# A graph layer with one tile of four split instead of two, seven input slots, and stores shared by two queues

**Profiler page.** One profiled execution on the slowest core, in us unless ns is written; L12 is line 12 of the kernel. 1 busy time (PEld: TensorE's weight loads), 2 busy tenths in 40 slices (PEclk: granted clock), 3 DMA queues, 4 the chain that ended last, 5 costly groups with the idle time before them and its releaser, 6 DMA issues.

```text
span 1001.4 us, 10085 instructions
## 1 busy us (share of the span) xinstructions
PE 896.8 (90%) x3072; PEld 545.5 (54%) x3072; DVE 797.9 (80%) x1472; ACT 388.0 (39%) x682; POOL 618.0 (62%) x514
## 2 busy tenths in 40 slices
PE   6949999999999999989999999799997999798740
PEld 5814444666665666556665656466664666465430
DVE  4799997579796889597996989497967889389656
ACT  5951411344333543244344433253324434252322
POOL 5100022777885789487967878487957887477410
PEclk9969999999999999999999999899998999899975
DMA  9969999999999999999999999999999999999100
GB/s 207 205 162 330 282 334 320 308 313 345 322 328 285 328 336 336 307 284 337 328 335 295 333 346 331 263 312 330 319 321 260 327 322 325 271 270 245 42 11 11
DMA packets 297285, 282.02 MB, mean 282 GB/s; under 512 B 9872, under 2 KB 297232, under 8 KB 297232
## 3 DMA queue, kind: packets, MB, share of 16 engines
q10 hardware_dynamic: 152336, 141.38, 50.8%
q1 hardware_dynamic: 144896, 140.00, 50.2%
HBM read 277.15 MB, written 4.19 MB: 281 GB/s over the span
## 4 chain that ended last, share of the span: by engine, by line
PE 63%; DVE 16%; ACTq 9%; ACT 6%; POOL 2%; issue 2%; DMA 1%; DVEq 0%; POOLq 0%
PE psum L843 35%; PE psum L855 8%; PE psum L856 8%; PE psum L857 8%; DVE a_in L328 7%; ACTq L679 4%; ACTq L263 3%; ACT y L707 2%; PE psum L901 2%; POOL a_low L784 2%; ACTq L712 2%; ACT a_high L599 2%; DMA x_all<-x 1%; DVE L L418 1%; PE psum L880 1%
## 5 line engine op out<-in xcount | busy, mean ns | idle before, releaser
L784 POOL TENSOR_TENSOR a_low<-a_in,a_high 128x512 fp32r<-128x512 f32 x448 | 558.0, 1280 | 200.7 <-ACT a_high L599 199.8
L328 DVE STREAM_TRANSPOSE a_in<-a_in 128x2048 f32<-128x2048 f32 x256 | 570.7, 2281 | 8.5 <-DMA a_in<-adj 7.2
L843 PE MATMUL psum<-a_in,L 128*128 128x512 f32 x1152 | 539.9, 600 | 18.5 <-DVE L L418 14.5
L599 ACT ACTIVATE a_high<-a_in 128x1024 fp32r<-128x1024 f32 x224 | 234.7, 1059 | 390.1 <-issue 161.2
L843 PEld LDWEIGHTS psum<-a_in,L 128*128 128x128 f32 x1152 | 220.4, 193 | 211.1 <-issue 173.1
L855 PE MATMUL psum<-a_high,L_high 128*128 128x512 f32 x448 | 264.2, 590 | 37.1 <-POOL a_low L784 37.1
L856 PE MATMUL psum<-a_low,L_high 128*128 128x512 f32 x448 | 180.9, 404 | 0.0
L857 PE MATMUL psum<-a_high,L_low 128*128 128x512 f32 x448 | 179.7, 401 | 0.0
L855 PEld LDWEIGHTS psum<-a_high,L_high 128*128 128x128 f32 x448 | 85.7, 191 | 110.8 <-issue 100.0
L856 PEld LDWEIGHTS psum<-a_low,L_high 128*128 128x128 f32 x448 | 86.2, 192 | 60.0 <-issue 49.5
L857 PEld LDWEIGHTS psum<-a_high,L_low 128*128 128x128 f32 x448 | 85.7, 191 | 20.7
(11 more groups left out here) (197 smaller groups left out, 518.6 us busy)
## 6 DMA issues: line engine op xcount, KB each, us to landing
a_in<-adj SPq DMA_DIRECT2D x260, 512.0 KB, 9.9
a_in<-adj ACTq DMA_DIRECT2D x252, 512.0 KB, 12.4
x_rows<-x ACTq DMA_DIRECT2D x32, 128.0 KB, 11.8
x_all<-x SPq DMA_DIRECT2D x28, 128.0 KB, 5.2
out<-y ACTq DMA_DIRECT2D x28, 128.0 KB, 7.3
x_all<-x ACTq DMA_DIRECT2D x4, 128.0 KB, 6.4
out<-y ACTq DMA_DIRECT2D x8, 64.0 KB, 1.8
w_embed<-embed ACTq DMA_DIRECT2D x1, 64.0 KB, 2.6
```

The source lines that it names most:

```text
L328: v.transpose(unit, unit).then_inc(unit_turned, 1)
L599: a.activation(a_high[:, h % HIGH_SLOTS, :, :].rearrange("p i (g r) -> p g i r", r=R), a_in[slot][:, :, columns_of(at)].rearrange("p g (i ...
L784: last = g_e.tensor_tensor(a_low[slot][:, :, columns], a_in[slot][:, :, columns], rounded.bitcast(F32), ALU.subtract)
L843: last = t_e.matmul(bank, L[:, UNIT_TILES * w + i, :], a_in[slot][:, :, at + R * i:at + R * (i + 1)], start=begins and i == (SPLIT_TILES i ...
```

**Timings so far.**

| what | value |
|---|---|
| median of 3 runs | 995.13 us (993.33 to 995.71) |
| the profiled execution | 1003.18 us, span 1001.4 us |
| PE busy | 896.8 us, 90% |
| VectorE busy | 797.9 us, 80% |
| GpSimd busy | 618.0 us, 62% |
| ScalarE busy | 388.0 us, 39% |
| mean granted TensorE clock | 0.956 |
| mean DMA rate | 282 GB/s |
| chain that ended last | PE 63%, DVE 16%, ScalarE's DMA issues (ACTq) 9%, ACT 6%, POOL 2%, issue 2%, DMA 1% |

**Computes.**

```python
def _norm(v):          return jnp.maximum(jnp.linalg.norm(v, axis=-1, keepdims=True), EPS)
def log_map_zero(y):   n = _norm(y); return jnp.arctanh(jnp.clip(n, 0.0, MAX_TANH)) * y / n
def exp_map_zero(v):   n = _norm(v); return jnp.tanh(n) * v / n
def h_mul(x, W):       return exp_map_zero(log_map_zero(x) @ W)
# h_add(x, b): (c_x * x + c_b * b), with c_x and c_b made of x.x, x.b and b.b per row

h = h_add(h_mul(x, embed), embed_bias[None, :])
neigh = exp_map_zero(adj @ log_map_zero(h))                 # adj is 8192 x 8192 f32, 268 MB
out = h_add(h_mul(jnp.concatenate((x, neigh), axis=1), layer), layer_bias[None, :])
return _layernorm(x + out, axis=-1)                         # x and out are 8192 x 128 f32
```

**Change tried.** Of a unit's four tiles one is split instead of two (SPLIT_TILES); there are seven slots `a_in` instead of six. ScalarE scales the rows of a pair two tiles at a time, at four hooks in four units, where it scaled eight in one; it no longer issues all four quadrants of the stores and of the loads of `x_rows`: SyncE does quadrants 0 and 1 between its loads of adj, ScalarE 2 and 3. In ScalarE's loop the rounding for a later unit stands before the hooks of the unit, not behind. Hooks of the chains are at other units. At the end ScalarE lifts the last block before it scales and stores the block before. SyncE now waits for all stores.

```diff
@@ -35,13 +35,13 @@
 PART = ALL_TILES // PARTS
 PART_UNITS = PERIOD // PARTS
 X_PARTS = 8
-IN_SLOTS = 6
-
-
-SPLIT_TILES = 2
+IN_SLOTS = 7
+
+
+SPLIT_TILES = 1
 HIGH_SLOTS = 4
 HIGH_AHEAD = 3
-HIGH_L_AT = 14
+HIGH_L_AT = 20
 LOW_L_FIRST = 12
 X_SLOTS = (IN_SLOTS - 2, IN_SLOTS)
 JUNK_SLOT = IN_SLOTS - 3
@@ -58,18 +58,22 @@
 
 
 AHEAD = 2 * PERIOD
-FIRST_EVEN, EVEN_PE, EVEN_ACT, LOAD_X = 30, 17, 16, 6
+FIRST_EVEN, EVEN_PE, EVEN_ACT = 30, 17, 16
+STORED = 2
 PAIR_PE = dict(project=1)
-PAIR_ACT = dict(lift=0, v_tanh=7, squares=12, log=17, tanh=22, store=AHEAD + 4)
-PAIR_DVE = dict(sums=6, y=11, log_argument=16, m_norm=21, coefs=26, residual=AHEAD, variance=AHEAD + 1,
-                shift=AHEAD + 2)
-PAIR_POOL = dict(rest=28)
-SHORT_ACT = dict(lift=0, v_tanh=7, squares=10, log=13, tanh=16, store=26)
-SHORT_DVE = dict(sums=6, y=10, log_argument=13, m_norm=16, coefs=19, residual=23, variance=24, shift=25)
-SHORT_POOL = dict(rest=21)
-LAST_X = 24
-LAST_ACT = dict(v_tanh=22, squares=25, log=27, tanh=29, store=31)
-LAST_DVE = dict(sums=21, y=24, log_argument=27, m_norm=29, coefs=31, residual=31, variance=31, shift=31)
+PAIR_ACT = dict(lift=0, v_tanh=4, squares=9, log=14, tanh=19,
+                store_0=AHEAD + 5, store_1=AHEAD + 6, store_2=AHEAD + 7, store_3=AHEAD + 8)
+PAIR_DVE = dict(sums=6, y=11, log_argument=16, m_norm=21, coefs=26, residual=AHEAD + 1, variance=AHEAD + 2,
+                shift=AHEAD + 3)
+PAIR_POOL = dict(rest=26)
+SHORT_ACT = dict(lift=0, v_tanh=4, squares=7, log=10, tanh=13, store_0=21, store_1=22, store_2=23, store_3=24)
+SHORT_DVE = dict(sums=6, y=9, log_argument=12, m_norm=15, coefs=18, residual=21, variance=22, shift=23)
+SHORT_POOL = dict(rest=19)
+LAST_ACT = dict(v_tanh=20, squares=23, log=26, tanh=28)
+LAST_DVE = dict(sums=22, y=25, log_argument=28, m_norm=30, coefs=31, residual=31, variance=31, shift=31)
+
+LOAD_X, STORE = 7, 10
+LOAD_X_ACT, STORE_ACT, LAST_X, SHORT_STORE = 4, 10, 25, 27
 
 
 class Numbers:
@@ -262,6 +266,18 @@
             for q in quads:
                 eng.dma_start(a_in[slot][R * q:R * (q + 1), :, :], adj_v[m, j, k, q]).then_inc(step_landed[slot], DMA)
 
+        def load_x(eng, f, quads):
+            wait(eng, res_made, f)
+            for q in quads:
+                eng.dma_start(x_rows[R * q:R * (q + 1), :, :], x_v[f, q]).then_inc(x_landed, DMA)
+
+        def store(eng, c, quads):
+            tiles = tiles_of(c)
+            eng.wait_ge(out_made, c + 1)
+            for q in quads:
+                eng.dma_start(out_v[tiles.start // V_TILES, q, :, tiles.start % V_TILES::tiles.step, :],
+                              y[R * q:R * (q + 1), of(tiles), :]).then_inc(stored, DMA)
+
         def load_x_part(eng, n, quads):
             for f in range(PAIRS // X_PARTS * n, PAIRS // X_PARTS * (n + 1)):
                 for q in quads:
@@ -314,8 +330,16 @@
                     if m == 0 and s == X_SLOTS[0]:
                         sp.wait_ge(x_turned, PERIOD)
                         sp.wait_ge(x_squared, PERIOD)
+                    if m > 0 and s == LOAD_X:
+                        load_x(sp, m - 1, QUADS_OF_SP)
+                    if m > 1 and s == STORE:
+                        store(sp, m - 2, QUADS_OF_SP)
                     wait(sp, unit_multiplied, PAIR_UNITS * m + 2 * (s - IN_SLOTS) + 2)
                     load_adj(sp, m, s, range(QUADS) if m == 0 and s < FILLED_BY_SP else QUADS_OF_SP)
+            load_x(sp, PAIRS - 1, QUADS_OF_SP)
+            for c in range(PAIRS - 2, PAIRS + 1):
+                store(sp, c, QUADS_OF_SP)
+            sp.wait_ge(stored, QUADS * DMA * len(CHAINS))
 
         @block.vector
         def _(dve):
@@ -604,9 +628,9 @@
                 for n in range(PAIR_UNITS):
                     u = PAIR_UNITS * m + n
                     refills(u)
-                    run(hooks, n)
                     if u + HIGH_AHEAD in SPLITS:
                         high(u + HIGH_AHEAD)
+                    run(hooks, n)
 
             def high_L(w):
                 tiles, high = split_of(w)
@@ -670,20 +694,15 @@
                 a.activation(plain, turned, ACT.Copy)
                 a.activation(squares, turned, ACT.Square).then_inc(block_copied, 1)
 
-            def load_x(f):
-                if f == 0:
-                    act.wait_ge(L_made, PERIOD)
-                else:
-                    act.wait_ge(res_made, f)
-                for q in range(QUADS):
-                    act.dma_start(x_rows[R * q:R * (q + 1), :, :], x_v[f, q]).then_inc(x_landed, DMA)
-
             def front(m):
                 hooks = [(FIRST_EVEN if m == 0 else EVEN_ACT, lambda: lift_block(2 * m))]
                 if m > 0:
-                    hooks.append((LOAD_X, lambda: load_x(m - 1)))
+                    hooks.append((LOAD_X_ACT, lambda: load_x(act, m - 1, QUADS_OF_ACT)))
+                if m > 1:
+                    hooks.append((STORE_ACT, lambda: store(act, m - 2, QUADS_OF_ACT)))
                 if m == PAIRS - 1:
-                    hooks.append((LAST_X, lambda: load_x(m)))
+                    hooks.append((LAST_X, lambda: load_x(act, m, QUADS_OF_ACT)))
+                    hooks.append((SHORT_STORE, lambda: store(act, m - 1, QUADS_OF_ACT)))
                 return hooks
 
             def chain(c):
@@ -701,22 +720,27 @@
                                             accum_out=N.y_sq[:, i:i + 1])
                     last.then_inc(s["y_squared"], 1)
 
-                def store():
+                def scale(part):
                     act.wait_ge(s["shift_made"], c + 1)
-                    for i, t in enumerate(tiles):
+                    for i in range(STORED * part, STORED * (part + 1)):
+                        t = tiles[i]
                         last = a.activation(y[:, t, :], y[:, t, :], ACT.Identity,
                                             bias=N.shift[:, i:i + 1], scale=N.scale[:, i:i + 1])
-                    last.then_inc(out_made, 1)
-                    act.wait_ge(out_made, c + 1)
-                    for q in range(QUADS):
-                        act.dma_start(out_v[tiles.start // V_TILES, q, :, tiles.start % V_TILES::tiles.step, :],
-                                      y[R * q:R * (q + 1), of(tiles), :])\
-                            .then_inc(stored, DMA)
+                    if i == n - 1:
+                        last.then_inc(out_made, 1)
 
                 lift = (("lift", lambda: lift_block(CHAINS[c][0] + 1)),) if CHAINS[c][1] == 2 else ()
                 return lift + (("v_tanh", v_tanh), ("squares", squares),
                                ("log", lambda: take_log(N, s, "log_asked", "log_taken", c)),
-                               ("tanh", lambda: take_tanh(N, s, c)), ("store", store))
+                               ("tanh", lambda: take_tanh(N, s, c))) + \
+                    tuple((f"store_{i}", lambda i=i: scale(i)) for i in range(n // STORED))
+
+            def tail():
+                lift_block(BLOCKS - 1)
+                for name, action in chain(PAIRS - 1):
+                    if name not in LAST_ACT:
+                        action()
+                store(act, PAIRS - 1, QUADS_OF_ACT)
 
             act.dma_start(w_embed[:, 0:D], embed).then_inc(embed_in, DMA)
             act.dma_start(b_embed[:, :], embed_bias.rearrange("(a n) -> a n", a=1).to_broadcast([P, D]))\
@@ -754,8 +778,8 @@
             first += [(6 + w // 2, lambda w=w: scale_L(PART_UNITS + w)) for w in range(PART_UNITS)]
             first += [(min(max(HIGH_L_AT + w, 4 * (w // 2) + w % 2 + 3), PAIR_UNITS - 1), lambda w=w: high_L(w))
                       for w in range(PERIOD)]
-            schedule(blocks, first, front, chain, PAIR_ACT, SHORT_ACT, LAST_ACT, lambda: lift_block(BLOCKS - 1))
-            act.wait_ge(stored, QUADS * DMA * len(CHAINS))
+            schedule(blocks, first, front, chain, PAIR_ACT, SHORT_ACT, LAST_ACT, tail)
+            store(act, PAIRS, QUADS_OF_ACT)
 
         @block.gpsimd
         def _(pool):
```

**After the run.** The kernel now needs 1.0% less time.

The changed kernel takes 983.84 us (977.78 to 989.55, 9 runs) against 995.13 us of the kernel before (9 runs). The ratio is 0.990, with a 95% interval of 0.9861 to 0.9938: faster by about 1%.

What follows compares the result with a forecast made beforehand. The prediction took TensorE to set the pace in the middle and waits between chain stages to bound the last stretch. Its terms, +5 - 2 - 6 - 8 = -11 us, gave 984 us, range 974 to 998.

Steps and rivals of the forecast that it cites:

- The longer units: TensorE, mid-kernel: one split tile lengthens a unit from 3.11 to 3.28 us, 5.4 us more on the first split pair.
- Stalls in the middle: Five middle pairs: smaller scaling, halved issues, rounding first and another slot remove nearly all idle time, 547 to about 545 us.
- The seventh slot: Middle pairs: one of four changes together expected to remove nearly all TensorE idle time; no size of its own.
- The last pair: TensorE's final pair, 121 us where 103.2 are needed, bound by chain stages waiting on each other: shrinks by some 6 us.
- The end: After TensorE's last matmul: lifting the last block at once, before scaling and stores, saves about 8 us.
- The rival outcome, 1,005 us: Stalls between pairs stay at 3 us each, last stretch gains nothing: +5 + 13 - 8; slower had chance 0.15.

**Why the total was right and several of its steps were not.**

The main cause, measured: the new order of ScalarE's and VectorE's work, with the DMA issues shared, is worth 30 us by the medians and 25 by the ratio (with two split tiles and six slots again, 964.3 us against 994.7). The single split gives back 6 us of it (970.4 us with six slots) and the seventh slot another 13 us (983.8 us; 7 and 9 us by the ratios). What is left is the 11 us of the result. The forecast of 984 us met the median to 0.2 us, but its terms of +5, -2, -6 and -8 us do not describe that. That it came so close is luck: a loss that it did not see and gains that it took too small made up for each other.

**The longer units: right.** The forecast took a unit from 3.11 to 3.28 us and the first split pair up by 5.4 us. Measured were 3.27 us and 108.3 us for the pair, 5.1 us more. The length of a matmul came from a stretch in which TensorE never stopped and from the distance between starts.

**Stalls in the middle: right in kind, the term too small in the trace.** The forecast was -2 us over five pairs; the traces have -5.5 us (547.2 to 541.7), all pairs at 108.3 us. But the forecast gave the credit to the smaller pieces, the halved issues and the seventh slot. With the new order, the smaller pieces and halved issues among it, but two split tiles and six slots, five pairs still take 538.5 us, 107.7 each, where 103.2 are needed. The kernel before with nothing changed but one split tile already does five pairs in 546.5 us: with one split tile ScalarE and GpSimd have less to do, and hardly a stall is left to remove. In exchange every pair is 5 us longer. The forecast also had ScalarE scale and issue eight transfers in one piece; in the kernel before the four stores follow the scaling after unit 4, and the four loads of x rows come after unit 6.

**The seventh slot: the step that was wrong in direction.** It was named among the things that remove idle time. It costs 13 us: without it the changed kernel takes 970.4 us, and with all seven slots but each refill issued two units later it takes 971.2 us. The slots were not what kept TensorE waiting. With one more step (2 MB of adj) on its way, ScalarE's DMA issues take longer, 192 us in sum against 131 us from 190 to 960 us, and everything behind them in ScalarE's stream, the rounding and the lift, waits too. In the changed kernel's own trace this happens in the last pair: a load takes 3.24 us to issue, and TensorE waits 4.53 us for the lift behind it. That pair takes 108.2 us there, and 100.1 with six slots. In a trace with seven slots and the old order at the end, a pair in the middle took 122.4 us that way instead of 108.3. ScalarE itself is busy for only 30% of the span, which says nothing about this.

**The last pair: found, undersized.** The forecast was -6 us, from 121 us where "103.2 are needed". The measure was wrong: TensorE's last pair was counted from 840.3 us, a mark that lies two units into it, and behind the mark stand 30 units of 3.11 us and 1.7 us of projections, 95 us. Stalls were 26 us, not 18. In the traces the stretch fell by 12.5 us, and with six slots it is 100.1 us with no stall at all. The place of the hooks holds the larger part: with six slots and only the short chain's hooks at their old units this stretch is 108.6 us, and with the whole old order and one split tile it is 112.9. VectorE's waits fit this in the last pair alone: its longest wait for ScalarE's 0.16 us tanh in the kernel before, 15.2 us, was there. Over the whole kernel such waits fell from 76.8 to 3.5 us, but VectorE then waited 75.3 us for TensorE's projections instead, so their sum explains nothing.

**The end: size and reason nearly right, but not the only way to it.** The forecast gave 8 us to lifting the last block before scaling and storing the one before it. The stretch behind TensorE's last unit fell by 11.4 us, from 40.4 to 29.0, and the lift moved from 9 us after TensorE's last matmul to 0.04 us. Two things can bring that, and either is nearly enough. One is the order: with two split tiles VectorE still ends the next-to-last block 4.7 us after TensorE, as it did by 5.5 us in the kernel before (966.4 to 961.0), and the new order makes the stretch 30.5 us. The other is VectorE's being on time: in the changed kernel it ends that block before TensorE is done, and with only the order of lift and scaling put back the stretch is 30.7 us. So the order is worth 1.7 us there, and some 9 us where VectorE is late (30.5 against 40.0 us, kernels that differ in the split and in the rest of the new order too). The old place of the short chain's hooks alone, which makes VectorE 8.5 us late, puts 5.1 us back with six slots.

**What made up for the misses.** The two traces add up to -25.5 us, more than twice the forecast. Usual runs of the changed kernel are 6 us longer than its profiled one, those of the kernel before 8 us shorter than its. That the changed kernel's runs scatter over 12 us fits waits behind long issues, seen in its own fastest execution in the last pair and in another seven-slot kernel in the middle; a longer execution of the changed kernel itself was not traced, so this stays open. The rival outcome, 1,005 us, kept stalls of 3 us per pair and put them down to VectorE and the adjacency transfers. Its sum put these stalls at +13 us; five pairs of 108.6 + 3 us are 558 us, 11 more than 547. In the changed kernel's trace the five pairs have no stall at all; where a pair in the middle did stall, with seven slots and the old order at the end, it was behind ScalarE's issues.

What the hook units (8 to 13 us are lost without the short ones), the shared queues (6 to 13 us without) and the end's order are worth is measured for each by itself; these prices need not add up. Rounding ahead of the hooks and scaling in pieces were not tried alone.

**What to carry to other kernels.**

On an engine that also issues DMAs, compute can stand behind transfers. Before buffers are added there, sum up its issue rows and see whether single issues take several times as long as the shortest: here they did, more depth made it worse, and holding back the refill was worth as much as taking the buffer away (971.2 and 970.4 us against 983.8). Where a wait between two engines disappears, look whether it comes back one hook earlier, as VectorE's 76 us did, before a gain is put down to it. Two cures for one wait hide each other: put back one at a time, each looks cheap. Where a change bundles several things, run each half, as a total that fits can hide +13 and -30.

**What the runs showed of the hardware.**

- The time of one issue is not fixed. Two issues of 512 KB took 0.92 us on ScalarE's queue at some places, and single ones over 3 us at others (3.24 us in the changed kernel). With one step less on its way, ScalarE's issues took 131 us in sum instead of 192, while the core read 319 and 318 GB/s. With six slots and two split tiles they took 266 us, so depth alone does not set it.
- One issuing engine was not enough. SyncE alone, issuing at 2.42 us per 512 KB, 21 loads without a break, read 221 GB/s, both together 318 GB/s, at a DMA share of 1.13 and 1.11. The busy share of the DMA engines does not tell these apart. The Trainium skill, in "DMA: Bandwidth & Descriptors", section "Issuing engines are not separate DMA queues", has DMAs of all issuers run on the same 16 DMA engines, so that issuing from several only saves the time to initiate them, which "is usually small relative to the DMA itself". Here a second issuer raised the rate from 221 to 318 GB/s, and without it the kernel took 348 us more (1331.5 against 983.8), so the measurement decides. Whether it is the issue itself that takes 2.42 us, or a wait in it for the transfers ahead, no run separates.
- The granted clock was 1.00, the 2.4 GHz level, in every stage shown in which TensorE had no idle time, and 0.94 in the pair of 122.4 us that had 9.1 us of it. That pair was 14.1 us longer than the undisturbed 108.3, so there the stall cost more than its own length. It was the same in the changed kernel's last pair: 4.5 us of idle time, a clock of 0.97, and 8.1 us more than with six slots.
